# The first stage's transform products with 65 moving columns instead of 128

**Trace summary.** How to read it: one execution, slowest core, us unless ns; L and a number is a source line. 1 busy time by engine, 2 the same in 40 slices (tenths; PEclk the granted TensorE clock), 3 DMA queues, 4 the chain that set the end, 5 groups by cost and what they waited for, 6 DMA issues and landing times.

```text
span 1016.7 us, 17398 instructions
## 1 busy us (share of the span) xinstructions
PE 841.1 (83%) x6316; PEld 563.3 (55%) x6316; DVE 606.2 (60%) x1008; ACT 480.8 (47%) x826; POOL 123.8 (12%) x92
## 2 busy tenths in 40 slices
PE   6969989789888936788888999968998796558885
PEld 5738754455536525267676678535565453433774
DVE  5953465732365999575711545566133779985656
ACT  4833356155415557335266354543454254844440
POOL 0000000000000056002720000000000000830047
PEclk9979999799999977799889899988999998769996
DMA  8683000000003500012478500000000043000026
GB/s 231 201 322 144 2 2 1 0 2 1 2 0 104 205 35 1 1 43 84 202 236 331 239 1 1 2 1 1 1 1 2 0 186 147 1 1 1 2 84 248
DMA packets 41575, 77.89 MB, mean 77 GB/s; under 512 B 1424, under 2 KB 34448, under 8 KB 35088
## 3 DMA queue, kind: packets, MB, share of 16 engines
q1 hardware_dynamic: 41488, 76.74, 20.7%
HBM read 56.55 MB, written 20.19 MB: 75 GB/s over the span
## 4 chain that ended last, share of the span: by engine, by line
PE 52%; issue 24%; DVE 14%; POOL 4%; ACT 3%; DMA 2%; POOLq 0%; DVEq 0%; SPq 0%; ACTq 0%
PE bank_a L437 9%; PE bank_v L676 4%; PE bank_a L460 3%; PE bank_v L602 3%; PE bank_v L437 3%; PE bank_a L433 3%; POOL big L1113 2%; PE bank_v L701 2%; PE bank_a L493 2%; DVE bn L1538 2%; PE bank_a L714 2%; PE bank_v L852 1%; PE bank_a L584 1%; PE bank_v L570 1%; POOL big L1107 1%
## 5 line engine op out<-in xcount | busy, mean ns | idle before, releaser
L1107 POOL TENSOR_TENSOR big<-big 128x512 f32<-128x512 f32 x44 | 60.5, 1394 | 733.2 <-ACT big L1055 733.2
L1501 DVE COPY h1w<-bank_v 128x512 f32<-128x512 f32 x64 | 39.8, 684 | 93.2 <-PE bank_v L701 93.2
L777 PE MATMUL bank_a<-cst,big 128*128 128x128 f32 x256 | 47.3, 349 | 51.4 <-POOL big L1107 27.5
L1113 POOL TENSOR_TENSOR big<-big 128x512 f32<-128x512 f32 x44 | 63.1, 1464 | 155.0 <-DVE big L1597 155.0
L777 PEld LDWEIGHTS bank_a<-cst,big 128*128 128x128 f32 x256 | 38.6, 181 | 61.2 <-issue 48.1
L1033 ACT ACTIVATE big<-bank_a,sm 128x512 f32<-128x512 f32 x64 | 44.0, 687 | 52.7 <-PE bank_a L437 52.7
L437 PE MATMUL bank_a<-big,m1s 128*128 128x512 f32 x128 | 59.2, 605 | 0.0
L1000 ACT ACTIVATE za<-big 128x512 f32<-128x512 f32 x64 | 40.4, 630 | 35.1 <-DVE big L1422 17.0
L1597 DVE TENSOR_TENSOR big<-bank_a,big 128x512 f32<-128x512 f32 x64 | 40.6, 682 | 26.2 <-PE bank_a L877 26.2
L1515 DVE SCALAR_TENSOR_TENSOR big<-big,sm,za 128x512 f32<-128x512 f32 x64 | 47.1, 736 | 9.0 <-DMA za<-x 9.0
L1060 ACT ACTIVATE big<-bank_a 128x512 f32<-128x512 f32 x64 | 36.2, 600 | 17.4 <-PE bank_a L777 17.4
(11 more groups left out here) (386 smaller groups left out, 1921.9 us busy)
## 6 DMA issues: line engine op xcount, KB each, us to landing
big<-x SPq DMA_DIRECT2D x16, 1024.0 KB, 16.5
za<-x SPq DMA_DIRECT2D x16, 1024.0 KB, 4.6
out<-big SPq DMA_DIRECT2D x16, 1024.0 KB, 3.9
za<-x SPq DMA_DIRECT2D x16, 512.0 KB, 3.8
zb<-x SPq DMA_DIRECT2D x16, 512.0 KB, 4.1
head_tables<-big SPq DMA_DIRECT2D x1, 3328.0 KB, 29.1
big<-head_tables SPq DMA_DIRECT2D x1, 3328.0 KB, 11.6
col<-cols SPq DMA_DIRECT2D x1, 869.0 KB, 4.8
```

The costliest lines, as they stand in the source:

```text
L777: last = tr(A(n)[:, N * j:N * j + N], big2[:, at:at + N], ident)
L1107: tt(big2[:, at], big2[:, at], big1[:, at], ALU.add).then_inc(x2_pool.sem, 1)
L1113: tt(dst, dst, tile_rows(big1, g), ALU.add).then_inc(out_pool.sem, 1)
```

**Starting point.**

| what | value |
|---|---|
| median of 3 runs | 1019.85 us |
| the profiled execution: its own time, its span | 1018.49 us, 1016.7 us |
| TensorE, weight loads, VectorE, ScalarE busy | 83%, 55%, 60%, 47% of the span |
| first stage, first image: TensorE's products | 11.1 to 51.4 us |
| first stage, second image: TensorE's products | 511.96 to 552.7 us |
| granted clock, 20 to 50 us | 1.00 |
| granted clock, 512 to 516, 516 to 520, 520 to 530 us | 0.50, 0.84, 1.00 |
| the products of line 460, x512 in both images | 275 ns median each, overlapping |
| ScalarE busy from 521 to 549 us (28 us) | 23.85 us |
| DMA share from 521 to 549 us | 0.84 |

**Reference program.**

```python
x = x + L0(_gn(x), ...)      # tokens: fno_layer -> k, q, v; attention; fno_layer; two mixing fno_layers
x = x + L1(_gn(x), ...)
...
def spectral_conv(x, wr, wi, bias, out_hw):
    ...
    xf = jnp.fft.rfft2(x, norm='forward')
    top = jnp.einsum('bixy,ioxy->boxy', xf[:, :, :h, :m2], w[:, :, :h])
    bot = jnp.einsum('bixy,ioxy->boxy', xf[:, :, H - h:, :m2], w[:, :, h:])
```

**Change tried.** The products of line 460 take the first 65 columns of the constant table (`fh`, the transform) as their moving operand and write 65 columns of each token's quarter of the bank. Before, they took the first 128 columns: `fh` and the 63 columns of `onecol` beside it. The products' number, their weights, the waits and ScalarE's copies are as they were.

```diff
                         n = AU("st1", 2 * q + r)
                         pe.wait_ge(act_done.sem, act_done.free(b, n))
                         for j in range(4):
-                            last = mm(A(n)[:, N * j:N * j + N], xh[q % 4][:, 4 * r + j, :], cst[:, 0:N],
+                            last = mm(A(n)[:, N * j:N * j + 65], xh[q % 4][:, 4 * r + j, :], K("fh"),
                                       start=True, stop=True)
                         last.then_inc(act_full.sem, 1)
```

**Predicted.** The prediction took TensorE to bound the second image's stage, with weight loads setting the pace and the first image off the path. It took 0.4 us from 1019.85 us, giving about 1019.5 us, range 1016 to 1027.

**After the run.** New time over old: 1.0585, so slower.

The kernel became slower: 1080.72 us, the median of 4 runs (1078.58 to 1082.73), against 1021.08 us before (1019.19 to 1023.86, 4 runs). The ratio is 1.0585, 95% interval 1.0548 to 1.0623. The profiled execution took 1079.04 us with a span of 1077.2 us; before it was 1018.49 us and 1016.7 us.

The account below looks back on a forecast made before the run.

Parts of the forecast that it names:

- Weights, not columns, set the pace of the transform products: Transform products of line 460: the weight load sets the pace of about 112 ns, so 65 columns run like 128.
- the predicted 0.4 us an image: Second image's stage: after each run of 32 products the next work follows 63 columns earlier, about 54 ns, eight times.
- The stage runs on the full clock, as it did.: Second image's stage: the clock begins at 0.50 and reaches 1.00 after some 5 us; a pair of steps takes 4.76 us.
- the sum: Whole kernel: 1019.85 - 0.4, about 1019.5 us, with nothing new for ScalarE and the loads to wait for.
- its strongest rival: Second image's stage: thinner products leave the clock at half, 33 us more, about 1053 us; chance 0.14 for slower by over 0.5%.
- In the first image TensorE is off the path, so nothing there can show.: First image's stage: TensorE ends at 51.4 us, VectorE takes the result only at 54.59 us, so no saving shows.
- The rival's price of 33 us: Second image's stage at half clock: seven pairs of steps of 4.76 us would take twice as long.
- A clock that rises late would cost a few us.: Second image's stage: milder case of the clock staying at half, a rise that only comes later, costing a few us.

Follow-up runs that it names:

- the bursts: Twelve products of 512 columns added ahead of each image's stage: on the 65-column kernel 1035.41 us, on the 128-column kernel before the change 1031.44 us.

**Why the prediction was wrong.**

Main cause: with 65 moving columns in all its transform products the first stage no longer raises TensorE's clock. The second image's stage is entered on half the clock, 1.2 GHz: in the kernel before, the clock fell to 0.50 just after 500 us, behind five us in which TensorE waited for VectorE in between and was busy for 3.1 us. With 128 columns it climbed to 1.00 after some 5 us; with 65 columns the granted clock was 0.50 for all 71 us of the second image's stage, and every product in it, changed or not, ran at half pace: the eight untouched records of the products that sum the squares (line 449) took 1.86 us in place of 0.99 us. What shows it is the cause: with twelve products of 512 columns ahead of each stage, whose results nobody reads, the same 65-column kernel took 1035.41 us in place of 1080.72 us, with the clock at 1.00 through the stage.

Point by point:

- *Weights, not columns, set the pace of the transform products, so narrower ones gain next to nothing.* This held. It was read from other products with weights of the same size and one moving column, sixteen records in 1.95 us as with 128 columns. At full clock 32 records take 3.72 us with 65 columns and 3.77 us with 128, so 0.05 us a pair of steps, the predicted 0.4 us an image. The Trainium skill (TensorE: Matmul & The Clock Gate, LDWEIGHTS) ties the load to the number of columns of the weights, by its formula 107 ns for 128. Full-clock records are 112 ns apart (sixteen in 1.95 us, the last one 275 ns long) and agree roughly; on the half clock they are 219 ns apart (32 in 7.02 us), which the formula doesn't follow, and there the measurement decides.
- *The stage runs on the full clock, as it did.* This step failed, and silently: the sum was made from durations at 1.00 and took it for granted that the stage would get there. That was a property of the work that the change thinned. The profile showed a stage entered at 0.50 and lifted only by its own products, and the change took 63 of 128 columns from most of them. The measured stage never left 0.50 and took 30.4 us longer. The prediction named a clock left at half as its strongest rival, with 1053 us and a chance of 0.14 for slower, and kept its range below it.
- *In the first image TensorE is off the path, so nothing there can show.* True only for a gain. TensorE had 54.59 - 51.4 = 3.2 us to spare there, and the stage grew by far more: the copy behind it moved from 54.59 to 81.98 us, and the next image began 29.3 us later. The rival's price of 33 us counted the second image alone, where the loss was 30.4 us; the first image added about as much. A slack protects up to its size and no further. The granted clock column gave no warning, as it read 1.00 there from the first microsecond. The timeline of the kernel before spoke against it:

```profile
11.10 5.94 PE L460 MATMUL bank_a<-cst,za 128*128 128x128 f32 x32
16.88 1.95 PE L460 MATMUL bank_a<-cst,zb 128*128 128x128 f32 x16
```

  The first 32 records took 5.94 us, while the next 16 took 1.95 us, a pace of 3.9 us for 32. With 65 columns the same records show the slow pace without a change:

```profile
10.76 7.09 PE L460 MATMUL bank_a<-cst,za 128*128 128x65 f32 x32
17.64 3.62 PE L460 MATMUL bank_a<-cst,zb 128*128 128x65 f32 x16
```

  So the first image's stage started on the slow clock too, and the column didn't say so.
- *A clock that rises late would cost a few us.* This held, as far as one trace shows it. With a product of 252 columns added behind every four, the clock did rise late, after some 18 us, and the kernel took 1055.0 us, 35 us more than before. Most of that is the added work, 0.44 us a product and 14 us an image; the slow start of the second image's stage cost 9 us in place of 2.7 us, about 6 us more.

The Trainium skill (TensorE: Matmul & The Clock Gate, What's actually happening) says that "the default state is throttled, and activity releases the throttle". These runs agree in part. The half clock was left in every stage with 128-column products in all or half of its banks, in the bursts, and with the 252 added columns; but with 65 columns in all of them, and the 512-column sums of squares between, it was not, though the profile shows TensorE busy for 60.00 of 60.00 us.

Open: what makes the clock rise. One added product behind every four raised it with 252 columns (1055.0 us) and not with 4 (1107.78 us), and no run shows by what measure; nor why it rose after some 6 us with half of the products narrow but only after 18 us with the 252 added columns. There the fast pace began in both images within two us behind the first sums of squares (they ended at 28.2 and 546.4 us), which raised nothing in the kernel with 65 columns alone.

**What to carry to other kernels.**

Before thinning the work of TensorE, look at the granted clock at the entry of the stage: where it starts at 0.50 and is lifted by the very work to be thinned, the thinner work may never lift it, as here, and then untouched products slow down too. An operand wider than needed can be free (here the weight load hid it) and still do a job. Where a stage has slack, price a loss there against the size of the slack and not against zero; and test a suspected clock loss by adding work: a kernel that has more to do and gets faster, with the granted clock higher in the same window, is strong evidence for the clock.

**What the runs showed of the hardware.**

- Raising and holding are different: the stage with 65-column products could not raise the clock in 71 us of back-to-back records, yet the same stage held it at 1.00 for 38 us when it was high at its start.
- A busy share of 100% in the profile is no sign of the full clock: 60.00 of 60.00 us busy at 0.50.
- Weight loads follow the clock: sixteen of 128x128 took 1.87 us at 1.00 and 3.53 us at 0.50.
- The granted clock column reads 1.00 from the start of the span in all these profiles, also where the pace is that of half the clock (the eight records of the sums of squares took 1.86 us in the first image after the change, the column read 1.00 from 10.7 to 82 us). The Trainium skill (TensorE: Matmul & The Clock Gate, Seeing it yourself) warns that trace events of the clock gate are not fully to be trusted, and the first image bears it out. Untouched products of a known duration are the better clock there.
